# Scoring three exact cross attentions from projected queries on two row halves instead of from keys folded with the query weights

**Profiler page.** One profiled execution on the slowest core, in us unless ns is written; L12 is line 12 of the kernel. 1 busy time (PEld: TensorE's weight loads), 2 busy tenths in 40 slices (PEclk: granted clock), 3 DMA queues, 4 the chain that ended last, 5 costly groups with the idle time before them and its releaser, 6 DMA issues.

```text
span 354.7 us, 7796 instructions; the slowest of 8 cores (353.1 to 354.7 us)
## 1 busy us (share of the span) xinstructions
PE 333.1 (94%) x2718; PEld 214.5 (60%) x2718; DVE 267.9 (76%) x561; ACT 254.1 (72%) x543; POOL 70.0 (20%) x98
## 2 busy tenths in 40 slices
PE   8999999999999999999999999999999798988796
PEld 7775333334567687643334576676767565766586
DVE  4788989997697556799994497327637989897853
ACT  3775697789556966678889637856873589798784
POOL 9288020000000000000000000000000356454530
PEclk9999999999999999999999999999999899899989
DMA  5960000000000000000000000000000000000000
GB/s 122 242 240 2 1 3 2 0 2 3 0 3 0 2 0 2 2 1 2 3 2 2 1 2 2 0 0 2 0 3 1 2 0 2 3 0 3 2 0 17
DMA packets 3258, 5.95 MB, mean 17 GB/s; under 512 B 790, under 2 KB 1942, under 8 KB 3222
## 3 DMA queue, kind: packets, MB, share of 16 engines
q1 hardware_dynamic: 3222, 5.46, 5.7%
HBM read 5.33 MB, written 0.13 MB: 15 GB/s over the span
## 4 chain that ended last, share of the span: by engine, by line
PE 57%; DVE 31%; ACT 7%; issue 4%; POOL 1%; DVEq 0%; ACTq 0%; POOLq 0%
DVE neg_max L1804 12%; PE banks L1266 8%; PE banks L1391 7%; PE banks L1282 6%; PE banks L1174 5%; PE banks L1353 5%; PE banks L1290 4%; DVE neg_max L1900 4%; PE banks L1322 3%; PE banks L1375 3%; PE banks L1342 3%; PE banks L1206 2%; DVE L1s_terms L1921 2%; PE banks L1197 2%; ACT probs L1566 2%
## 5 line engine op out<-in xcount | busy, mean ns | idle before, releaser
L1804 DVE TENSOR_REDUCE neg_max<-banks 128x2 f32<-128x1024 f32 x64 | 76.6, 1216 | 8.4 <-PE banks L1342 8.1
L1566 ACT ACTIVATE probs<-banks 128x512 f32<-128x512 f32 x128 | 69.9, 591 | 12.1 <-PE banks L1375 11.5
L1174 PE MATMUL banks<-mean_weights 128*128 128x128 f32 x306 | 51.4, 309 | 1.1 <-POOL eps L1076 1.0
L1174 PEld LDWEIGHTS banks<-mean_weights 128*128 128x128 f32 x306 | 44.5, 215 | 8.3 <-issue 5.2
L1132 POOL TENSOR_TENSOR hidden<-hidden,out_sums 128x256 f32<-128x256 f32 x10 | 7.3, 727 | 206.7 <-ACT out_sums L1579 206.7
L1391 PE MATMUL banks<-probs,v_ones 128*32 128x256 f32 x512 | 40.4, 390 | 0.0
L1149 POOL TENSOR_SCALAR probs<-probs,prob_reciprocals 128x512 f32<-128x512 f32 x32 | 24.6, 778 | 34.8 <-DVE prob_reciprocals L1913 34.7
L1607 ACT ACTIVATE probs<-banks,neg_max_scaled,quant_scalars 128x512 f32<-128x512 f32 x32 | 24.7, 782 | 8.5 <-DVE neg_max_scaled L1905 8.3
L1735 DVE TENSOR_REDUCE neg_max<-banks 128x8 f32<-128x616 f32 x24 | 19.0, 792 | 12.0 <-PE banks L1269 9.4
L1353 PE MATMUL banks<-parts,term_rows 128*128 128x256 bf16 x192 | 24.8, 273 | 0.5 <-DVE parts L1712 0.5
L1266 PE MATMUL banks<-wq_context_k,x 128*128 128x308 f32 x64 | 21.8, 432 | 0.5 <-DVE parts L1739 0.5
(11 more groups left out here) (181 smaller groups left out, 703.7 us busy)
## 6 DMA issues: line engine op xcount, KB each, us to landing
weights<-weights_in SPq DMA_DIRECT2D x3, 512.0 KB, 10.4
weights<-weights_in SPq DMA_DIRECT2D x3, 256.0 KB, 10.3
weights<-weights_in SPq DMA_DIRECT2D x1, 704.0 KB, 7.1
weights<-weights_in SPq DMA_DIRECT2D x1, 448.0 KB, 10.0
weights<-weights_in SPq DMA_DIRECT2D x2, 192.0 KB, 7.0
term_rows<-term_rows_in SPq DMA_DIRECT2D x4, 96.0 KB, 3.5
weights<-weights_in SPq DMA_DIRECT2D x1, 320.0 KB, 10.5
x<-x_t SPq DMA_DIRECT2D x2, 128.0 KB, 2.6
```

Source lines behind the costliest of these rows:

```text
L1174: nc.tensor.matmul(banks[:, place, 0:128], mean_w[:, :], mean_w[:, :], start=True, stop=True)
L1566: nc.scalar.activation(P[:, p.place["probs", (a, s, g, kt)], SEQ * e:SEQ * e + SEQ], bank(("score_t", args)), ACT.Exp, scale=SCALE[a]).the ...
L1804: nc.vector.tensor_reduce(nmax[:, ATTENTIONS.index(a), s, u, h:h + PAIR], banks[:, place:place + PAIR, :], AX.X, ALU.max, negate=True).the ...
```

**Timings so far.**

| | before |
|---|---|
| time, median of 3 runs | 356.92 us (356.69 to 361.91) |
| time of the profiled execution | 356.67 us |
| its span, slowest core (cores: 353.1 to 354.7) | 354.7 us |
| PE busy | 333.1 us (94%), 2718 instructions |
| DVE busy | 267.9 us (76%), 561 |
| ACT busy | 254.1 us (72%), 543 |
| POOL busy | 70.0 us (20%), 98 |
| chain that ended last | PE 57%, DVE 31%, ACT 7%, issue 4%, POOL 1% |
| granted clock, mean of the cores | 0.986 to 0.995 |

**Reference program.**

```python
Q = (q_in @ wq + bq).reshape(B, Sq, H, dk).transpose(0, 2, 1, 3)
K = (kv_in @ wk + bk).reshape(B, Skv, H, dk).transpose(0, 2, 1, 3)
V = (kv_in @ wv + bv).reshape(B, Skv, H, dk).transpose(0, 2, 1, 3)
scores = jnp.einsum('bhqd,bhkd->bhqk', Q, K) / math.sqrt(dk)
probs = jax.nn.softmax(scores, axis=-1)
attn = jnp.einsum('bhqk,bhkd->bhqd', probs, V)
```

**Modification.** The folded keys and the bias rows go, with all steps that made them. Queries are projected per stream as in the self attention (`to_q`), and DVE copies them out of the bank and adds the bias (`x_q`). The columns of the query and key weights are reordered on the host so that four heads of each of two groups share 64 rows: the key blocks are now 128 x 8 x 77, one half of the rows per group. A score step handles one tile of 128 rows and two groups: two products, each on 64 rows of the array, into two banks. The maximum and the shift have the sizes of before, but cover two groups of one tile instead of one group of two tiles, and a turn waits for the exponentials of both tiles. Shifted scores have four places per stream instead of two. TAKES and LEAD are new.

```diff
@@ the steps
     def cross_attention(a, s, x):
         src, ready = x
-        outputs, turned, products = [], {}, []
+        outputs, turned, products, exps = [], None, [], {}
+        x = add("tensor", "to_q", a, s, src, after=[ready])
+        queries = add("vector", "x_q", a, s, after=[x])
+        for e in range(GROUPS // HALVES):
+            for u in range(TILES):
+                x = add("tensor", "x_score", a, s, e, u, after=[queries, blocks_of[a]])
+                x = add("vector", "x_max", a, s, e, u, after=[x])
+                exps[e, u] = add("scalar", "x_exp", a, s, e, u, after=[x])
         for g in range(GROUPS):
-            x = add("tensor", "x_score", a, s, g, src, after=[ready, wq_k[a], bias_rows.get(a)])
-            x = add("vector", "x_max", a, s, g, after=[x, turned.get(g - X_SLOTS)])
-            exps = [add("scalar", "x_exp", a, s, g, after=[x])]
             probs = []
             for pair in range(2):
-                turned[g] = add("tensor", "turn_x", a, s, g, pair, after=exps + [turned.get(g) or turned.get(g - 1)])
+                turned = add("tensor", "turn_x", a, s, g, pair, after=[exps[g // HALVES, u] for u in range(TILES)] + [turned])
...
         for a in EXACT_CROSS:
-            blocks = add("gpsimd", "context_blocks", a, after=[keys[a], read])
-            for g in range(GROUPS):
-                read = add("tensor", "context_m", a, g, after=[blocks, read])
-                wq_k[a] = add("scalar", "context_m", a, g, after=[read, wq_k.get(a)])
-            if a in BIASED_CROSS:
-                for g in range(GROUPS):
-                    read = add("tensor", "context_bias", a, g, after=[blocks, read])
-                    hi = add("scalar", "bias_hi", a, g, after=[read, less])
-                    rest = add("vector", "bias_rest", a, g, after=[hi, row])
-                    mid = add("scalar", "bias_mid", a, g, after=[rest])
-                    less = add("vector", "bias_less", a, g, after=[mid])
-                    row = add("scalar", "bias_row", a, g, after=[less])
-                bias_rows[a] = row
+            blocks_of[a] = add("gpsimd", "context_blocks", a, after=[keys[a]])
@@ tensor engine
                     elif kind == "x_score":
-                        a, s, g, src = args
...
-                        for u in range(TILES):
-                            out_bank = banks[:, p.place[kind, key] + u, 0:CHUNK]
-                            i = nc.tensor.matmul(out_bank, source(src)[:, 128 * u:128 * u + 128],
-                                                 M[:, EXACT_CROSS.index(a), g, :], start=True, stop=a not in BIASED)
-                            if a in BIASED:
-                                i = nc.tensor.matmul(out_bank, ones[:, :],
-                                                     chunk(bias_rows[:, BIASED_CROSS.index(a), :], g),
-                                                     start=False, stop=True)
+                        a, s, e, u = args
+                        emptied((kind, args))
+                        pe.wait_ge(*at("k_blocks", (a, "c")))
+                        pe.wait_ge(*at("x_q", (a, s)))
+                        for b in range(HALVES):
+                            r = slice(HEAD_ROWS * b, HEAD_ROWS * b + HEAD_ROWS)
+                            k = K_BLOCKS[r, EXACT_CROSS.index(a), GROUP * e:GROUP * e + GROUP, :].rearrange("p h k -> p (h k)")
+                            i = nc.tensor.matmul(banks[:, p.place[kind, args] + b, 0:CHUNK],
+                                                 XQ[r, s, 128 * u:128 * u + 128], k, start=True, stop=True)
+                        i.then_inc(*mark("x_scored", args))
@@ vector engine
+                    elif kind == "x_q":
+                        a, s = args
+                        dve.wait_ge(*at("to_q", args))
+                        if a in BIASED:
+                            nc.vector.tensor_scalar(XQ[:, s, :], half(("to_q", args)), col(f"{a}.bq"), None, ALU.add).then_inc(
+                                *mark("x_q", args))
+                        else:
+                            nc.vector.tensor_copy(XQ[:, s, :], half(("to_q", args))).then_inc(*mark("x_q", args))
@@ durations that the scheduler plans with, in us
-               "times_v": 0.47, "x_score": 1.03, "turn_x": 0.44, "context_k": 0.18, "context_v": 0.22, "context_m": 0.62,
-               "context_bias": 0.52, "int_score": 0.43, "turn_probs": 0.45, "int_times_v": 0.3, "cross_score": 0.14,
+               "times_v": 0.47, "x_score": 0.56, "turn_x": 0.44, "context_k": 0.18, "context_v": 0.22,
+               "int_score": 0.43, "turn_probs": 0.45, "int_times_v": 0.3, "cross_score": 0.14,
```

More of the change, by code:

```diff
@@ L97 @@
 KEPT = ("L0s", "L0c", "L3s", "L3c",)
-BIASED_CROSS = ("L1c", "L2c")
-BIAS_PARTS = 3
 CHUNK = GROUP * CTX
-X_SLOTS = 2
+HALVES = 2
+HALF_HEADS = HEADS // HALVES
+WIDE = HALVES * CHUNK
+X_SLOTS = 3
 LATE = ("L3n2", "L3c", "L3n3", "L3")
@@ L105 @@
             ("L3_xattn_ff_b1", 8), ("L3_xattn_ff_b2", 1)] +
-           [(f"{a}.b{w}", BIAS_PARTS if w == "q" and a in EXACT_CROSS else 1) for a in BIASED for w in "qk"] +
+           [(f"{a}.b{w}", 1) for a in BIASED for w in "qk"] +
            [("max_rows", 1)] + [(f"L3_xattn_d_{w}{i}", 1) for i in "12" for w in "qkvw"])
@@ L162 @@
     "scalar": {"rstd": 0.8, "exp": 0.48, "out_reciprocals": 0.75, "x_exp": 0.58, "x_probs": 0.48,
-               "int_exp": 0.76, "turned_probs": 0.91, "cross_exp": 1.58, "turned_cross": 0.9, "context_m": 0.35,
+               "int_exp": 0.76, "turned_probs": 0.91, "cross_exp": 1.58, "turned_cross": 0.9,
                "context_k": 0.2, "spread_k": 0.6, "spread_q": 0.6},
-    "gpsimd": {"weight_centred": 1.2, "clear_values": 2.4, "context_blocks": 2.4, "out_scale": 0.7, "mask_q": 0.4, "mask_k": 2.3, "int_round": 0.78, "cross_round": 1.27},
+    "gpsimd": {"weight_centred": 1.2, "clear_values": 2.4, "context_blocks": 1.2, "out_scale": 0.7, "mask_q": 0.4, "mask_k": 2.3, "int_round": 0.78, "cross_round": 1.27},
     "sync": {}}
@@ L169 @@
 SAME_ENGINE = 0.02
-BIAS_TAKES = 0.28
 TABLE_LOAD = 1.3
 CHOICE = 0.05
-LEAD = {('load', 2): 195.7, ('load', 3): 102.6, ('load', 4): -52.7, ('load', 5): 33.1, ('load', 7): 36.7,
-        ('load', 8): 4.0, ('load', 9): 8.0, ('load', 10): 3.0, ('identity',): -94.6, ('center_vectors',): 94.1,
-        ('vectors_centred',): 55.6, ('weight_mean', 'L1s'): 27.4, ('weight_centred', 'L1s'): -77.4,
[128 rows of a table removed]
-        ('store', 0, ('x_add', ('L3', 0))): -180.6, ('center', 'L3n2', 1): 54.8, ('square', 'L3n2', 1): 45.6,
[9 rows of a table removed]
-        ('store', 1, ('x_add', ('L3', 1))): 29.6}
+LEAD = {('load', 2): -24.0, ('load', 3): -66.0, ('load', 4): 225.0, ('load', 5): 0.5, ('load', 6): -30.8,
+        ('load', 7): 127.0, ('load', 8): 11.4, ('load', 9): -41.8, ('load', 10): 93.8, ('identity',): 15.3,
+        ('center_vectors',): 198.3, ('vectors_centred',): -26.1, ('weight_mean', 'L1s'): -17.8,
[112 rows of a table added]
+        ('down', 'L3', 0): -205.7, ('ff_add', 'L3', 0): -9.5, ('store', 0, ('x_add', ('L3', 0))): -200.1,
[9 rows of a table added]
+        ('store', 1, ('x_add', ('L3', 1))): -12.7}
 X_LOADED, WEIGHTS_LOADED, FIRST_LOADS_ISSUED = (4.9, 5.7), (6.0, 14.3), 5.5
-SWITCH = {"int_score": "rows", "score": "half", "score_t": "half", "times_v": "quarter", "int_times_v": "quarter", "cross_times_v": "quarter"}
+SWITCH = {"x_score": "half", "int_score": "rows", "score": "half", "score_t": "half", "times_v": "quarter", "int_times_v": "quarter", "cross_times_v": "quarter"}
 SWITCH_TAKES = 0.1
@@ L354, in add @@
             takes = SHIFTED_TAKES[kind]
-        if kind == "x_score" and args[0] in BIASED:
-            takes += BIAS_TAKES
         self.steps.append(Step(engine, kind, args, takes, [x for x in after if x], start))
@@ L574, in context_scores @@
     def context_scores():
-        read, row, less = None, None, None
         for a in EXACT_CROSS:
-            blocks = add("gpsimd", "context_blocks", a, after=[keys[a], read])
-            for g in range(GROUPS):
-                read = add("tensor", "context_m", a, g, after=[blocks, read])
-                wq_k[a] = add("scalar", "context_m", a, g, after=[read, wq_k.get(a)])
-            if a in BIASED_CROSS:
-                for g in range(GROUPS):
-                    read = add("tensor", "context_bias", a, g, after=[blocks, read])
-                    hi = add("scalar", "bias_hi", a, g, after=[read, less])
-                    rest = add("vector", "bias_rest", a, g, after=[hi, row])
-                    mid = add("scalar", "bias_mid", a, g, after=[rest])
-                    less = add("vector", "bias_less", a, g, after=[mid])
-                    row = add("scalar", "bias_row", a, g, after=[less])
-                bias_rows[a] = row
+            blocks_of[a] = add("gpsimd", "context_blocks", a, after=[keys[a]])
     weights = {n: None for n, c in W_LOAD.items() if c < 2}
@@ L597, in plan @@
     identity = add("vector", "identity", start=11.0)
```

(143 more changed lines are left out.)

18 lines of the change are left out of this document (4 added, 14 removed), and 258 rows, old and new, of the table LEAD.

**Forecast.** PE was taken to bound the biased cross attentions, PE and DVE both nearly full between 19 and 60 us. From 356.9 us, 8 net in the cross stages and 5 for the fold gave 343.9, predicted as 344 us, range 337 to 351.

**Outcome.** Change in run time: -4.5%.

The changed kernel takes 342.27 us (median of four runs, the fastest at 341.29), the kernel before 357.06 us in the same set: 14.8 us less. The ratio is 0.9547 with a 95% interval of 0.9444 to 0.965; the interval is wide because the four runs of the kernel before hold one of 361.91 us beside 356.69 to 357.20.

What follows compares the result with a forecast made beforehand.

Steps and rivals of the forecast that it cites:

- The step that the fold shares its stretch with the long maxima: Self attention's long maxima: 8.1 us of PE products and 8 us of DVE go, half hides, 5 us gained.
- The step that PE saves 13 us in the cross attentions: L0c, L1c, L2c: 2.4 us saved per biased stream, 1.8 per L0c stream; 13 us of PE, 8 net.
- The mechanism: Cross attention scores: two f32 products on different row halves overlap, so a pair costs one product, 0.58 us.
- what the forecast charged for projections: Six cross streams: projection, copy and handoff before the first score, and a first turn needing both row tiles; 5 us.
- PE's saving as kept in full: Biased cross attentions, PE busy 58.55 of 60 us: PE time saved there should mostly be kept.
- The forecast's strongest way to the other side: Cross attentions: half-row f32 products don't overlap, biased streams win nothing, 362 us; slower by over 2% given 0.03.

**Why the prediction was right in its sum, and where its terms were off.**

**The main cause.** With the keys no longer folded, PE has 20 f32 products less in the self attention of L0. That stretch got 9.5 us shorter (its last transposed score at 84.1 instead of 93.6 us), of 14.3 us of the whole span. Putting 20 dead products of that size back into the changed kernel, ahead of the scores of that stretch, took it from 342.3 to 353.4 us, and moved that same score to 95.3 us. This shows that PE's time is paid in full in the changed kernel where the products were put; it doesn't part the missing work from the new order that came with it.

**The sum.** 344 us was forecast from 356.9 (-8 in the cross attentions, -5 for the fold); 342.3 us came, inside the range of 337 to 351. The size of the sum was in part luck: two terms were off in opposite ways, the cross attentions by 2.6 us too much and the fold by 4.5 too little.

**The step that the fold shares its stretch with the long maxima, so that half of it hides and 5 us are left,** was undersized (5 us against 9.5), and its reason doesn't hold. It set 8.1 us of PE and 8 us of DVE side by side and let half hide, with no number for PE's products of the bias rows, another 5.3 us. With PE's products left in place and only ACT's and DVE's part of the fold taken out, the kernel of before took 354.9 us, 1.65 us less. On PE, 20 products ahead of the scores cost 11.1 us when put back. So the two engines did not share a saving by half, though one was busy for 36.2 and the other for 38.7 of 41 us. That what counts is whose work stands between a score and the maximum that waits for it fits both runs; where the products stood in the kernel of before, their price was not measured.

**The step that PE saves 13 us in the cross attentions, gives 5 back and keeps 8 net** was oversized. The stretch with the first cross attention (L0c) gave 1.9 us and the one with the other two (L1c, L2c) 3.5 us, 5.4 together. The mechanism was right: two f32 products on the two row halves overlap. Two score steps (four products) take 1.21 us on halves and 2.34 us on all 128 rows, and with products on all rows, nothing else changed on any engine's order, the kernel took 349.6 us instead of 342.3. This agrees with the Trainium skill, TensorEngine Tiling (Array Packing), Key Properties, where tiles of the array can work in parallel. The bias products were worth 3.1 us: without these 32 alone the kernel of before took 353.4 us. The two amount to 10.5 us (each measured on another kernel, so the sum is rough), and 5.4 came. The 5 us between them are what the forecast charged for projections, their copies by DVE (six, 0.43 to 0.48 us each) and the later first turn; no run took these apart. What was mis-sized is how much of PE's time reaches the end: the overlap saves 13.6 us of PE (24 steps of (2.34 - 1.21) / 2 us) and brought 7.4, the bias products save 4.2 (32 times 0.13) and brought 3.1. The forecast took PE's saving as kept in full, since PE was busy 58.55 of 60 us there.

**Left out of the forecast: the order.** The changed work pays only in an order made for it. With the old table of priorities the changed kernel took 358.4 and 361.9 us. Its first transposed scores came at 50.5 us instead of 34.0, ACT did nothing between 30 and 50 us, and the granted clock there was 0.83. Taking the whole fold out of the kernel of before, with every engine's order of the rest held, made it slower, 363.4 us. There the granted clock was 0.50 between 30 and 60 us, that is 1.2 instead of 2.4 GHz, after PE had been idle for 2.5 us behind a DVE copy that ended with POOL's block. The forecast's strongest way to the other side, that halves don't overlap, would by these runs have cost 7.4 us (349.6 us, still faster) where the forecast put 362; an unfit order costs 16 to 20. That was the larger danger, and the diff showed that a new table came with the change, but not how good it was.

**What stays open.** How much of the 9.5 us an equally well tuned order of the old work could have had wasn't tried. Measured one at a time, PE's fold products (11.1 us), the overlap (7.4), the bias products (3.1) and the fold's part on DVE and ACT (1.65) come to 23 us, and the change gave 14.8. So these are prices, each in its own kernel, and not shares of the gain. The fall of the clock in the kernel of before without its bias rows or its whole fold was traced to one block of POOL's, which then ran at 34 instead of 45 us, straight behind another POOL operation; that this block alone, moved back, would cure it was not run. (With the block back at 45 us the clock stayed at 1.00, but PE's fold products were back too.)

**What to carry to other kernels.**

Price work that is taken out by what waits right behind it, and not by the busy share of its engine alone: 20 f32 products of PE ahead of the scores were worth 11 us, while 8 us of a DVE that was 88% busy, with some 15 us of ACT, were worth under 2. In a kernel with a planned order, removing steps and leaving the rest in place can lose more than the steps were worth, because a gap on PE is paid again in its clock; look at the granted clock of each stretch before believing that a removal "didn't help". Where a contraction falls into two independent halves of 64 rows, two f32 products into two banks cost as much PE time as one (1.21 us for two such pairs, 1.20 us for two products on all rows).

**What the runs showed of the hardware that was not expected.**

- A small DVE operation can be held while POOL works, and over two POOL operations in a row. A DVE copy of 8 columns, 0.17 to 0.20 us elsewhere in that kernel, took 3.45 us while POOL ran two operations of 128 x 1232 elements one behind the other, and ended with the second (36.63 and 36.60 us). With only the first beside it, in the kernel before, it took 1.25 us. One of 128 x 77 elements went from 0.20 to 2.19 us when POOL's blocks were doubled. The maxima, which read the banks, kept their 1.23 us beside POOL operations of that size in the kernel before. The Trainium skill, SBUF — State Buffer, SBUF: two separate sides, calls the ports that DVE and GpSimd share an exclusive lock on which the loser fully blocks; the traces agree. Doubling POOL's three blocks in the changed kernel cost 6.0 us (355.6 against 349.6 us), though POOL was busy only 19% of the time.
- PE's clock made the difference between a small gap and a large loss. In the kernel of before without the bias rows PE was busy 1.06 of 4 us between 34 and 38 us; from 38 to 56 us the granted clock was 0.50 to 0.54, and the two together made it 8.7 us slower than the kernel that kept the products and left out ACT's and DVE's part. The Trainium skill, TensorE: Matmul & The Clock Gate, Part 1, describes two such levels, 1.2 and 2.4 GHz, that follow how busy PE has been; the traces agree.
- A pair of f32 products on the two row halves takes as long as one product on all rows: two pairs 1.21 us, two products 1.20 us, with 308 columns each.
